# Two graph layers on one core: plain block products in the first unit of each layer, and weight sums on VectorE

**Profile.** The page is one execution under the profiler, slowest core; times in us unless marked ns, Lnnn a source line. Parts: engine busy times, 40 slices in busy tenths (PEclk is TensorE's granted clock), DMA queues, the critical chain, the costliest instruction groups (busy, mean ns, idle before and its releaser), DMA issues.

```text
span 2402.9 us, 53382 instructions
## 1 busy us (share of the span) xinstructions
PE 2286.0 (95%) x21568; PEld 1812.0 (75%) x21568; DVE 1768.3 (74%) x3296; ACT 930.8 (39%) x1737; POOL 1018.1 (42%) x1056
## 2 busy tenths in 40 slices
PE   3699999999999999999778999999999999999996
PEld 2577778887777888777656887777788777778874
DVE  6587777777777777777766777777777777777776
ACT  4443434334333443433443433343433343333331
POOL 5644344344344434443654434433443443443320
PEclk9799999999999999999889999999999999999998
DMA  8234444443444344344434554445455544554531
GB/s 223 54 84 98 91 106 93 103 103 79 94 100 106 91 104 105 77 97 112 119 106 119 115 129 117 119 104 130 113 121 126 116 123 105 123 118 126 126 80 60
DMA packets 471190, 259.09 MB, mean 108 GB/s; under 512 B 416416, under 2 KB 420512, under 8 KB 470944
## 3 DMA queue, kind: packets, MB, share of 16 engines
q1 hardware_dynamic: 470944, 255.68, 44.5%
HBM read 104.60 MB, written 50.33 MB: 64 GB/s over the span
## 4 chain that ended last, share of the span: by engine, by line
PE 84%; DVE 6%; POOL 4%; issue 2%; DMA 2%; ACT 1%; SPq 1%; DVEq 0%; ACTq 0%; POOLq 0%
PE ps_a L1349 9%; PE ps_a L1353 9%; PE ps_a L1351 9%; PE ps_a L1363 5%; PE ps_a L1365 5%; PE ps_a L1367 5%; PE ps_b L1353 5%; PE ps_b L1349 5%; PE ps_b L1351 5%; PE ps_d L1353 2%; PE ps_d L1349 2%; PE ps_d L1351 2%; PE ps_b L1365 2%; PE ps_b L1363 2%; PE ps_b L1367 2%
## 5 line engine op out<-in xcount | busy, mean ns | idle before, releaser
L546 POOL TENSOR_TENSOR ring<-xr,ring 128x384 f16<-128x384 f32 x496 | 504.0, 1031 | 661.4 <-ACT ring L713 661.4
L1349 PE MATMUL ps_a<-hop,w_hi 128*128 128x256 f16 x2304 | 634.9, 276 | 46.7 <-DVE w_lo L916 32.0
L1351 PE MATMUL ps_a<-hop,w_hi 128*128 128x256 f16 x2304 | 634.6, 275 | 0.0
L1353 PE MATMUL ps_a<-hop,w_lo 128*128 128x256 f16 x2304 | 634.2, 275 | 0.0
L983 DVE TENSOR_TENSOR m_lo<-stage,m_hi 128x512 f16<-128x512 f32 x288 | 227.6, 790 | 142.0 <-ACT m_hi L754 141.8
L754 ACT ACTIVATE m_hi<-stage 128x512 f16<-128x512 f32 x288 | 180.4, 626 | 386.6 <-DVE stage L974 222.0
L1349 PE MATMUL ps_b<-hop,w_hi 128*128 128x256 f16 x1152 | 315.6, 274 | 6.7 <-DVE stage L968 6.7
L1351 PE MATMUL ps_b<-hop,w_hi 128*128 128x256 f16 x1152 | 315.4, 274 | 0.0
L1353 PE MATMUL ps_b<-hop,w_lo 128*128 128x256 f16 x1152 | 315.3, 274 | 0.0
L1349 PEld LDWEIGHTS ps_a<-hop,w_hi 128*128 128x128 f16 x2304 | 227.7, 99 | 88.0 <-issue 24.0
L713 ACT ACTIVATE ring<-xr 128x384 f16<-128x384 f32 x498 | 251.7, 511 | 73.5 <-DMA hop<-ring 58.3
(11 more groups left out here) (196 smaller groups left out, 5131.3 us busy)
## 6 DMA issues: line engine op xcount, KB each, us to landing
h_rows<-z SPq DMA_DIRECT2D x64, 384.0 KB, 3.3
xr<-h_rows SPq DMA_DIRECT2D x64, 384.0 KB, 3.8
xr<-x_rows SPq DMA_DIRECT2D x62, 384.0 KB, 4.1
res<-x_rows SPq DMA_DIRECT2D x62, 384.0 KB, 4.0
out<-z SPq DMA_DIRECT2D x62, 384.0 KB, 3.0
mask<-adj_rows SPq DMA_DIRECT2D x32, 256.0 KB, 2.7
hop<-ring SPq DMA_TRANSPOSE x499, 2.8
res<-w_chunks SPq DMA_DIRECT2D x12, 384.0 KB, 5.3
```

The costliest lines, as they stand in the source:

```text
L546: nc.gpsimd.tensor_tensor(to[:, 1, :], piece_at(pair_rows(r), i), to[:, 0, :], ALU.subtract).then_inc(s_lo, 1)
L1349: nc.tensor.matmul(to, w_hi[:, w, k, at], h[:, k, :], start=(fresh and oo == 0 and k == 0), stop=False, skip_group_check=True)
L1351: nc.tensor.matmul(to, w_hi[:, w, k, at], h[:, HK + k, :], start=False, stop=False, skip_group_check=True)
L1353: ins = nc.tensor.matmul(to, w_lo[:, w, k, at], h[:, k, :], start=False, stop=(k == HK - 1), skip_group_check=True)
```

**Starting point.**

| | before |
|---|---|
| time, median of 3 | 2405.92 us |
| profiled execution: time / span | 2404.6 us / 2402.9 us |
| TensorE matmul busy | 2286.0 us (95%), 21568 matmuls |
| VectorE busy | 1768.3 us (74%), 3296 instructions |
| ScalarE busy | 930.8 us (39%) |
| GpSimd busy | 1018.1 us (42%) |
| chain that ended last | TensorE 84%, VectorE 6%, GpSimd 4%, issue 2%, DMA 2% |

**Reference program.**

```python
h = relu(layernorm(x))                                  # x: (128, 64, 768)
for l in range(2):
    m_left  = einsum('bsh,oh->bso', h, W_left[l])       # W_*: (768, 768)
    m_right = einsum('bsh,oh->bso', h, W_right[l])
    u_left  = einsum('bih,bjh->bij', h, m_left) / sqrt(768)
    u_right = einsum('bih,bjh->bij', h, m_right) / sqrt(768)
    u = u_left * triu(adj) + u_right * transpose(triu(adj, k=1))
    e = exp(u) * adj
    attention = e / (sum(e, axis=2, keepdims=True) + 1e-10)
    ctx = attention @ (einsum('bsh,oh->bso', h, W_lin[l]) + b_lin[l])
    h = relu(layernorm_ddof1(ctx) * ln_a[l] + ln_b[l])
return x + h
```

**Modification.** In units 0 and 16 each job forms the eight plain products of blocks in place of the seven passes, so that these units need neither S1 to S4 of their rows nor sums of weights; the evictions read the block's bank directly. A fourth raw block, B12, is split for them into buffers that are free at that time. All sums of weights, of both layers, move from GpSimd to VectorE, behind the splits of the raw blocks. Chunks get other buffers, so that all nine of the first layer have one of their own, and the order of loads, splits and transposes at both layers' starts is written out anew.

```diff
+B12 = 4
+BLOCKS = {11: ((A11, 0), (A12, 1)), 22: ((A21, None), (A22, 6)), 12: ((A11, None), (A12, 6)),
+          21: ((A21, 0), (A22, 1))}
+BLOCK_COUNTS = {11: (1, 2), 22: (7, 4), 12: (6, 3), 21: (None, 5)}
...
-        W_SLOT = (0, 1, 2, 3, 4, 5, 6, 0, 1) + (0, 1, 2, 0, 0, 5, 6, 0, 1)
+        W_SLOT = (3, 4, 5, 6, 1, 2, 7, 8, 9) + (0, 8, 0, 8, 0, 8, 0, 8, 1)
...
+        def is_plain(n):
+            return n in (0, NGROUP)
...
+        def blocks_of(chunks):
+            return [(c, step) for step in (0, 1, B12) for c in chunks]
...
+        EXCHANGE = {16: blocks_of((9,)), 18: blocks_of((10,)), 20: sums_of((9,)), 22: sums_of((10,)),
+                    33: blocks_of((11,))}
...
-            def weight_sums(c, half):
...
-                pool.wait_ge(s_w_lo, w_count(c, 0))
-                nc.gpsimd.tensor_tensor(b11, b12, b11, ALU.subtract).then_inc(s_wt, 1)
...
+            def own_weight_sums(c):
+                r, done = raw[W_SLOT[c]], 4 * OWN_SUMS.index(c)
+                b11, b21, b12, b22 = r[:, 0, 0:HK, :], r[:, 0, HK:K, :], r[:, 1, 0:HK, :], r[:, 1, HK:K, :]
+
+                dve.wait_ge(s_w_lo, w_count(c, B12))
+                nc.vector.tensor_tensor(b11, b12, b11, ALU.subtract).then_inc(s_wt, 1)
+                dve.wait_ge(s_wt, done + 1)
+                nc.vector.tensor_tensor(b12, b22, b12, ALU.subtract).then_inc(s_wt, 1)
+
+                dve.wait_ge(s_wt, done + 2)
+                nc.vector.tensor_tensor(b22, b22, b11, ALU.subtract).then_inc(s_wt, 1)
+                dve.wait_ge(s_wt, done + 3)
+                nc.vector.tensor_tensor(b21, b21, b22, ALU.subtract).then_inc(s_wt, 1)
...
             def m_low(n, par, i, c):
                 dve.wait_ge(s_m_hi, m_count(3 * n + i, c))
-                if c == 12:
+                if is_plain(n):
+                    nc.vector.scalar_tensor_tensor(m_at(m_lo, c), m_part(block_bank(par, i, c)), INV, m_at(m_hi, c),
+                                                   ALU.mult, ALU.subtract).then_inc(s_m_lo, 1)
+                elif c == 12:
...
+            def first_unit(n, par, r):
+                place["pair"] = 0
+                for step in (0, 1, B12):
+                    lo(2, step)
+                    lo(3, step)
+                m_low(n, par, 0, 11)
+                own_weight_sums(0)
+                x_stats(r, 0)
+                x_stats(r, 1)
+                m_low(n, par, 0, 22)
+                x_shift(r, 0)
+                own_weight_sums(1)
+                x_shift(r, 1)
+                weight_lo(0, 1)
+                m_low(n, par, 0, 12)
+                weight_lo(1, 1)
+                own_weight_sums(2)
+                own_weight_sums(3)
+                m_low(n, par, 0, 21)
+                weight_lo(2, 1)
+                weight_lo(3, 1)
+                m_low(n, par, 1, 11)
+                for step in (0, 1, B12):
+                    lo(4, step)
+                    lo(5, step)
+                m_low(n, par, 1, 22)
+                for step in (0, 1, B12):
+                    for c in (6, 7, 8):
+                        lo(c, step)
+                m_low(n, par, 1, 12)
+                own_weight_sums(4)
+                m_low(n, par, 1, 21)
+                place["pair"] = 1
+                x_stats(r + 1, 0)
+                x_stats(r + 1, 1)
+                own_weight_sums(5)
...
+            def m_block(n, par, i, c):
+                pe.wait_ge(s_w_lo, split_of(n, i, c))
...
+                bank, layer = block_bank(par, i, c), n // NGROUP
+                for second, (o, w) in enumerate(BLOCKS[c]):
+                    if i == 0:
+                        pe.wait_ge(s_op[o], op_count(2 * n + 1, o))
+                    h = hop[par][o]
+                    for oo in range(2):
+                        at = slice((2 * i + oo) * P, (2 * i + oo + 1) * P)
+                        of = slice(oo * P, (oo + 1) * P)
+                        to = bank[:, oo * 2 * P:(oo + 1) * 2 * P]
+                        for k in range(HK):
+                            high = w_hi[:, w, k, at] if w is not None else b12_of(layer, i)[:, 0, k, of]
+                            low = w_lo[:, w, k, at] if w is not None else b12_of(layer, i)[:, 1, k, of]
+                            nc.tensor.matmul(to, high, h[:, k, :], start=(second == 0 and oo == 0 and k == 0),
+                                             stop=False, skip_group_check=True)
+                            nc.tensor.matmul(to, high, h[:, HK + k, :], start=False, stop=False,
+                                             skip_group_check=True)
+                            ins = nc.tensor.matmul(to, low, h[:, k, :], start=False, stop=(k == HK - 1),
+                                                   skip_group_check=True)
+                    if BLOCK_COUNTS[c][second] is not None:
+                        ins.then_inc(s_p[BLOCK_COUNTS[c][second]], 1)
...
+            def plain_unit(n, par):
+                bpar = 1 - par
+                m_block(n, par, 0, 11)
+                if n:
+                    v_p3(n - 1, bpar, 1)
+                    v_p4(n - 1, bpar, 1)
+                m_block(n, par, 0, 22)
+                next_context(n, 0)
+                m_block(n, par, 0, 12)
+                next_context(n, 1)
+                m_block(n, par, 0, 21)
+                m_block(n, par, 1, 11)
...
```

More of the change, by code:

```diff
@@ L125, in pieces_of, with b12_of @@
             return t.rearrange("p (a f) -> p a f", a=2)
[L128 to L134, removed]
+        first_ring = ([pieces_of(m_flat[i // 2][:, i % 2 * H:(i % 2 + 1) * H]) for i in range(4)]
+                      + [pieces_of(stage_flat[:, i * H:(i + 1) * H]) for i in range(4)])
+        b12 = [t[:].bitcast(F16).rearrange("p (b k c) -> p b k c", b=2, k=HK) for t in (blin_bc, a_bc, b_bc)]
+        b12 += [hops[0][:, o].rearrange("p k r -> p (k r)").rearrange("p (b k c) -> p b k c", b=2, k=HK)
+                for o in (S1, S4, S1)]
+        b12_v = [t[:].rearrange("p a h -> p (a h)").bitcast(F16)[:, 0:2 * HK * HALF]
+                 .rearrange("p (b k c) -> p b k c", b=2, k=HK) for t in (res, z)]
+        def b12_of(layer, job):
+            return b12[3 * layer + job] if job < 3 else b12_v[layer]
         ps_a = ctx.enter_context(nc.psum_tensor("ps_a", [P, 2, 512], F32))
@@ L210, in build @@
         s_out = [sem(f"rows_stored{t}") for t in range(2)]
-        s_w_in = [sem(f"w_in{t}") for t in range(7)]
+        s_w_in = [sem(f"w_in{t}") for t in range(10)]
+        s_w_in2 = [sem(f"w_in_second{t}") for t in range(10)]
         s_blin = sem("blin_in")
@@ L408, in unit @@
                 ends, begins = is_unit(n, NGROUP - 1), is_unit(n, NGROUP)
[L409 to L414, removed]
+                sums = has_next(n) and not is_plain(n + 1)
                 if has_next(n):
@@ L452, in unit @@
                         load_res(n - 1, 3)
-                if has_next(n):
+                if begins:
+                    load_chunk(13)
+                    load_chunk(14)
+                if sums:
                     transpose(n, r, S2)
@@ L457, in unit @@
                     store(n - 1, before, 2)
[L458 to L464, removed]
+                if sums:
                     transpose(n, r, S1)
                     transpose(n, r, S4)
+                if has_next(n):
                     load_rows(n, nl, 1)
+                if begins:
+                    load_chunk(17)
                 if has_before(n):
@@ L473, in unit @@
                     sp.dma_start(b_bc[:], ln_b[1:2, :].broadcast_to([P, H])).then_inc(s_ab, 16)
-                if ends:
-                    load_chunk(12)
+                if begins:
+                    load_chunk(15)
+                    load_chunk(16)
                 if has_next(n):
@@ L479, in unit @@
                         transpose(n, r + 1, i)
+                if first:
+                    first_products(3)
+                    sp.dma_start(a_bc[:], ln_a[0:1, :].broadcast_to([P, H])).then_inc(s_ab, 16)
+                    sp.dma_start(b_bc[:], ln_b[0:1, :].broadcast_to([P, H])).then_inc(s_ab, 16)
+                if sums:
                     for i in (S2, S3, S1, S4):
@@ L578, in unit @@
                 before, nl, r = has_before(n), next_layer(n, layer), 2 * (n + 1)
+                prep = has_next(n)
+                sums = prep and not is_plain(n + 1)
                 place["pair"] = 0
[L581 to L587, removed]
                 tri_mask(n)
-                if has_next(n) and nl == 0:
+                if prep and nl == 0:
                     x_pow(r, 0)
@@ L603, in unit @@
                     c_pow(n - 1, 1)
-                if has_next(n):
+                if prep:
                     h_lo(r, A21)
                     h_lo(r, A22)
+                if sums:
                     for i in (S1, S3, S2, S4):
@@ L610, in unit @@
                     c_pow(n - 1, 2)
-                for slot in (10, 11, 12, 13):
-                    chunk(slot)
-                if has_next(n):
```

(280 more changed lines are left out.)

595 lines of the change are left out of this document (319 added, 276 removed), and 3 rows, old and new, of the table CHUNKS.

**After the run.** New time over old: 0.9902, so faster.

The changed kernel takes 2381.12 us (2380.71 to 2384.52, four runs), beside 2405.36 us of the kernel before in the same measurement: a ratio of 0.9902, 95% interval 0.9885 to 0.992. That is 24.2 us less.

A forecast was written before the change was run, and what follows sets the result against it. TensorE bounds steady state, untouched; VectorE becomes the limit in the plain units. 2406 - 28 (start) - 10 (second layer) = 2368 us, rounded up to 2371 for what the walk missed; 8 in 10 between 2350 and 2394.

The forecast's parts named there:

- The losses at the layers' starts: Where each layer begins, TensorE waits for weights: about 77 us lost in the first 150 us, about 44 between 1150 and 1300.
- the 32.0 us that it called waits for split weights: Part of the first layer's loss, standing directly as TensorE waits for split weights, one of them 21.4 us long.
- The price on TensorE: One more block product per job: 72 matmuls per plain unit, 7.5 us each unit, 15 us for both.
- The gain of the start, 28 us: At the first layer's start, unit 0 ends near 119 us instead of 147: 28 us gained, extra products included.
- The walk: Following VectorE's order, taken as the new limit in the plain units, to the end of unit 0, near 119 us.
- 0.9 us for a sum on VectorE: Assumed time of a sum on VectorE, against 1.3 us today, since GpSimd will be quieter; no row shows it.
- The second layer, 8 to 12 us: At the second layer's start, where VectorE is already busy 103 of 150 us, a gain of 8 to 12 us.
- The strongest way to the other side: Sums cost 1.3 us, VectorE queues serially ahead of evictions, nothing won, 15 us extra products: 2421 us; slower given 0.10.

**Why the prediction was right, and where its parts were off.**

The forecast was 2371 us, between 2350 and 2394; the kernel took 2381.12 us.

**The main cause.** Most of the gain comes from the plain products in the first unit of each layer, together with the buffers and orders written for them. With them alone, the sums left on GpSimd, the kernel took 2383.81 us beside 2402.78 us before, 19.0 us less; the whole change won 24.2 us in its own measurement. Moving the sums to VectorE without the plain products took 2397.0 us, 5.8 us less. What the plain products take away at the start is read from TensorE's listed waits in the first 150 us, 62.3 us before and 36.1 us after. The first matmul starts at 16.2 us instead of 21.4. Behind it, waits for split weights fall from 16.7 us to none, and waits for banks that the joins and copies of the seven passes free fall from 14.0 to 0.7 us; waits for the low half of `m` (the products with `W_left` and `W_right`, from which the scores are formed) grow from 8.4 to 16.6 us. So the sums that are no longer needed are one part, and the joins that are no longer needed are another of nearly the same size. The runs do not part the plain products from the buffers and orders, nor from the halved number of pieces of the rows at the start. One order alone may count: GpSimd's product with the mask, behind which ScalarE stood still for 11.8 us before, began at 54.9 us before and begins at 41.1 us after, and no run tried that in the kernel before.

**The losses at the layers' starts.** The prediction read 77 us and 44 us of lost TensorE time off the counts of matmuls, said that TensorE waits for weights there, and that the change acts there alone. The place was right: by the time at which one matmul stands that each unit has once (the one with the block of ones), 24.4 us are gained by unit 0 and 14.0 us in units 15 and 16, and nothing in any other stretch; unit 1 loses 9.9 us, units 2 to 14 lose 3.3 and units 17 to 31 lose 1.8. The reason was right in part. Of the 32.0 us that it called waits for split weights, 21.4 us were the time to the first matmul, of which 16.2 us remain. And at the second layer none of TensorE's listed waits before was for a split weight: they were 18.3 us for the low half of `m` and 13.9 us for banks.

**The price on TensorE.** It was put at 72 matmuls for each plain unit; the page after has 144 more in all. The 15 us for them are inside what was measured and were not run by themselves. TensorE's busy time rose by 7.1 us only (2286.0 to 2293.1 us), but its mean granted clock rose, too, from 0.980 to 0.988.

**The gain of the start, 28 us: the term that was mis-sized.** "Walking through its order, I reach the end of unit 0 near 119 us instead of 147" was close at unit 0, where 24.4 us were gained. But the sum took this as the gain of the start, and unit 1 gave 9.9 us back, so that 14.5 us stayed. The walk stopped one unit too early. The sums of the last chunk of the first layer had been put into unit 1; on the issuing queue two transposes wait for them and the next rows' load stands behind the transposes, so VectorE waited 6.5 us for rows and TensorE 4.8 us for the bank that VectorE frees behind their statistics. With that load alone issued earlier, unit 1 took 73.9 us instead of 81.1, and the kernel 2368.14 us; 2.7 us over the unit's 71.2 us of before remain unexplained. The 9.9 us are about the 10 us by which the forecast of 2371 us was too low.

**What hid inside unit 0.** The walk through VectorE's order names no idle time of that engine. VectorE stood still for 10.9 us, waiting for GpSimd, which waited for a mask that came behind five chunks of weights. With the two steps on GpSimd exchanged, unit 0 ended 10.1 us earlier and the kernel took 2366.75 us. That the walk was near all the same is in part luck, a second error the other way: it charged 0.9 us for a sum on VectorE, and the 30 sums in unit 0 took 19.7 us, where 0.9 us each would make 27.0. The walk is not on record step by step, so that these 7.3 us set off most of the 10.9 us is an estimate.

**The second layer, 8 to 12 us.** It brought 14.0 us, a little over the forecast, of it 8.6 us in unit 15, which forms the seven passes as before, and 5.5 us in the plain unit 16. With the sums left on GpSimd it was 9.1 us (units 15 and 16 in 179.7 us instead of 188.8): unit 15 took 74.4 us instead of 87.6, and the plain unit 16 took 105.3 us instead of 101.2, longer than before. So the faster sums count there, too, in the plain unit; by themselves, without the plain products, they won nothing at that place (190.2 us, in an execution that took 6.5 us more than the median of that kernel). Unit 15 prepares the rows and weights of unit 16 and, by the code, no longer forms S1 to S4 of those rows; between its landmarks VectorE was busy 58.2 us instead of 63.1 and GpSimd 14.3 instead of 48.2. Which part of this made it shorter was not tested. The prediction had no sum for its 8 to 12 us, so the near match is in part luck.

**The strongest way to the other side** was a sum at 1.3 us and VectorE as a serial queue ahead of the evictions. VectorE did take more of the chain (6% to 10%) and was busy 119.86 of 150 us at the second layer, but its sums were mostly short: the 72 took 0.64 us on average, and only seven of them, all beside work of GpSimd, took 1.15 us or more.

**What stays open.** Units 2 to 14 took 917.1 us after and 913.8 us before. The kernels of the experiments lie between 914.4 and 918.0 us in that stretch; the one with the old products took the 918.0 us, in the long execution that was traced. So this has not been tied to any part of the change. Open are also the shares of buffers, orders, joins and sums in the gain, and what exactly made unit 15 shorter.

**What to carry to other kernels.**

Where an algorithm saves arithmetic with prepared operands, the first tile may be better off with the plain form: here, at 15 us more on TensorE by the count of matmuls, the change won 38 us at two starts, 10 of which were given back in the unit behind the first. When work is put off from a crowded stretch, follow it to where it lands: what waits for it there, and what stands behind that on the same in-order engine or queue. A small transfer that heads such an order (here a mask behind five weight chunks) is to be issued early, or its consumer put behind work that doesn't need it.

**What the runs showed of the hardware.**

The time of a subtraction of 128 x 384 float32 on VectorE depended on whether GpSimd worked at the same time. VectorE's timeline of the kernel after, at two places (start us, us, what):

```profile
53.06 0.56 DVE L1087 TENSOR_TENSOR hop<-hop 128x384 f32<-128x384 f32 x1
...
97.34 1.24 DVE L1087 TENSOR_TENSOR z<-z 128x384 f32<-128x384 f32 x1
```

and GpSimd's around the second place:

```profile
96.85 1.31 POOL L611 TENSOR_TENSOR xr<-xr 128x384 f32<-128x384 f32 x1
98.12 1.31 POOL L615 TENSOR_TENSOR xr<-xr 128x384 f32<-128x384 f32 x1
```

The same operation took 0.56 us alone and 1.24 us beside GpSimd's. Of the 72 sums the 55 without overlap average 0.56 us, the 15 that overlap GpSimd's work by more than 0.3 us average 0.93 us (0.55 to 1.24). The Trainium skill, in "SBUF — State Buffer", section "Who interferes with whom", says that a VectorE instruction with two inputs in SBUF contends with a GpSimd instruction that reads SBUF; this trace agrees, 1.24 us against 0.56 us.

The two long waits of TensorE cost more than their length. Around the wait of 12.9 us that ended at 57.7 us, and around the wait of 4.8 us in unit 1, which ended at 176.8 us, the windows of the kernel after read (columns as in the earlier trace rows, the granted clock third from the end):

```profile
40.00:60.00 20.00, 7.12 (x89) 6.38 (x87) 15.11 (x23) 9.29 (x14) 6.52 (x7) 0.73 0.17 37
60.00:80.00 20.00, 17.34 (x153) 14.88 (x150) 19.90 (x24) 11.59 (x23) 11.65 (x9) 0.93 0.43 89
...
170.00:180.00 10.00, 5.16 (x30) 3.34 (x29) 5.90 (x17) 4.18 (x7) 2.87 (x4) 0.77 0.33 112
180.00:190.00 10.00, 10.00 (x97) 6.47 (x96) 6.19 (x12) 3.02 (x7) 6.13 (x7) 0.89 0.50 80
```

So TensorE was granted partly the lower of its two levels (1.2 instead of 2.4 GHz). With the early load of rows the whole of unit 1 ran at 1.00. There TensorE was busy 69.74 us for 668 matmuls, where the changed kernel took 72.29 us for 666, and idle 4.26 us instead of 8.71: of the 7.0 us between the two windows 4.45 us are idle time and 2.55 us are slower matmuls. In unit 0, with the scale ahead of the mask, the wait of 12.9 us fell to 3.5 us and the granted clock up to the end of the unit rose from 0.91 to 0.97.
